# Four phases in one program without barriers, rows handed over by halves, and bn_aggr in the layer norm

## What was changed

All four phases are in one `Block`, so no barrier stands between them; only semaphores order the engines. The first half of the rows is scaled as soon as its statistics and its rows are there, and the second half is scaled inside the next phase (for moe0 into attention both are still scaled at the end). The next phase transposes and copies each half by itself and forms its first products by halves, in `up_first` for the experts; `half_ahead` puts the first half's products before the second half's transposes. ScalarE now takes both `x_high` casts and the copies to `xT`. The mean and the variance of a tile come from one `bn_aggr`, and one addition of epsilon remains. The zero products are changed to 1, 10 and 6 at the ends of the phases, with up to 4 (`pauses`) inside the next.

```diff
         self.nc.vector.bn_stats(self.stats[:, t, :], rows).then_inc(self.taken, 1)
-    def join(self, v, half):
+    def join(self, v, t):
+        v.wait_ge(self.taken, self.number * self.TAKEN + t + 1)
+        self.nc.vector.bn_aggr(self.mean_var[:, t, :], self.stats[:, t, :]).then_inc(self.joined, 1)
+    def finish(self, v, half):
         ts = slice(half * HTC, (half + 1) * HTC)
-        even, odd = self.stats[:, ts, 0:3], self.stats[:, ts, 3:6]
-        v.wait_ge(self.taken, self.number * self.TAKEN + (half + 1) * HTC)
-        self.nc.vector.tensor_tensor(self.sums[:, ts, :], even, odd, ALU.add)
-        self.nc.vector.tensor_tensor(self.gap[:, ts], even[:, :, 1], odd[:, :, 1], ALU.subtract).then_inc(self.settled, 1)
-    def square_gap(self, v, half):
-        ts = slice(half * HTC, (half + 1) * HTC)
-        v.wait_ge(self.settled, self.number * self.SETTLED + 2 * half + 1)
-        self.nc.vector.scalar_tensor_tensor(self.gap_square[:, ts], self.gap[:, ts], 0.25, self.gap[:, ts], ALU.mult,
-                                            ALU.mult)
-        self.nc.vector.tensor_scalar(self.inner[:, ts], self.sums[:, ts, 2], 1.0 / C, LN_EPS, ALU.mult,
-                                     ALU.add).then_inc(self.settled, 1)
-    def finish(self, v, half):
-        ts = slice(half * HTC, (half + 1) * HTC)
-        v.wait_ge(self.settled, self.number * self.SETTLED + 2 * half + 2)
-        self.nc.vector.tensor_tensor(self.var_eps[:, ts], self.inner[:, ts], self.gap_square[:, ts],
+        v.wait_ge(self.joined, self.number * self.JOINED + (half + 1) * HTC)
+        self.nc.vector.tensor_scalar(self.var_eps[:, ts], self.mean_var[:, ts, 1], LN_EPS, None,
                                      ALU.add).then_inc(self.variance_ready, 1)
-        self.nc.vector.tensor_scalar(self.mean[:, ts], self.sums[:, ts, 1], 0.5, None,
-                                     ALU.mult).then_inc(self.variance_ready, 1)
     def statistics_of_half(self, v, half, rows_of):
         for t in range(half * HTC, (half + 1) * HTC):
             self.take(t, rows_of(t))
-        self.join(v, half)
-        self.square_gap(v, half)
+        for t in range(half * HTC, (half + 1) * HTC):
+            self.join(v, t)
         self.finish(v, half)
     def statistics(self, v, rows_of):
         self.take(0, rows_of(0))
         self.take(1, rows_of(1))
+        self.join(v, 0)
+        self.join(v, 1)
         self.take(2, rows_of(2))
-        self.join(v, 0)
+        self.finish(v, 0)
         self.take(3, rows_of(3))
-        self.square_gap(v, 0)
-        self.join(v, 1)
-        self.finish(v, 0)
-        self.square_gap(v, 1)
+        self.join(v, 2)
+        self.join(v, 3)
         self.finish(v, 1)
     def on_pool(self, pool, half):
         ts = slice(half * HTC, (half + 1) * HTC)
-        pool.wait_ge(self.variance_ready, self.number * self.VARIANCE + 2 * half + 1)
+        pool.wait_ge(self.variance_ready, self.number * self.VARIANCE + half + 1)
         self.nc.gpsimd.tensor_tensor(self.rstd[:, ts], self.var_eps[:, ts], self.minus_half[:, ts],
                                      ALU.pow).then_inc(self.rstd_ready, 1)
     def scale(self, v, half):
         v.wait_ge(self.rstd_ready, self.number * self.RSTD + half + 1)
-        v.wait_ge(self.variance_ready, self.number * self.VARIANCE + 2 * half + 2)
+        v.wait_ge(self.joined, self.number * self.JOINED + (half + 1) * HTC)
         for t in range(half * HTC, (half + 1) * HTC):
             cols = slice(t * P, (t + 1) * P)
-            self.nc.vector.tensor_scalar(self.xn[:, cols], self.x[:, cols], self.mean[:, t:t + 1], self.rstd[:, t:t + 1],
+            self.nc.vector.tensor_scalar(self.xn[:, cols], self.x[:, cols], self.mean_var[:, t, 0:1], self.rstd[:, t:t + 1],
                                          ALU.subtract, ALU.mult).then_inc(self.normed, 1)
...
-        block = ctx.enter_context(nc.Block())
...
-            keep_busy(nc, ps_y, quiet, 12)
+            keep_busy(nc, ps_y, quiet, 1)
...
             gate_values(1)
             statistics(0)
             scale_values(1)
+            v.wait_ge(x_kept, 1)
+            following.scale(v, 0)
             statistics(1)
-            for b in range(2):
-                v.wait_ge(x_kept, b + 1)
-                following.scale(v, b)
+        return x_kept
...
-        ps_x = [ps_b[:, 0, 0:HT], ps_b[:, 1, 0:HT]]
-        block = ctx.enter_context(nc.Block())
+        ps_x = [ps_b[:, 0, 0:HT], ps_b[:, 3, 0:HT]]
...
             loads.wait(pe)
             for t in range(TC):
+                if t == HTC:
+                    keep_busy(nc, ps_b[:, 3, :], quiet, 1)
                 norm.wait_normed(pe, t + 1)
                 last = nc.tensor.transpose(ps_x_half[t // HTC][:, t % HTC * P:(t % HTC + 1) * P],
                                            norm.xn[:, t * P:(t + 1) * P], ident[:])
                 if t % HTC == HTC - 1:
                     last.then_inc(turned, 1)
-            pe.wait_ge(xT_ready, 2)
-            for s, at in enumerate((W_QP, W_KP)):
-                mm(ps_a[:, s, :], w[:, at:at + P], xT[:], start=True, stop=True).then_inc(phase_done, 1)
+            for half in range(2):
+                pe.wait_ge(xT_ready, half + 1)
+                cols = slice(half * HT, (half + 1) * HT)
+                for s, at in enumerate((W_QP, W_KP)):
+                    last = mm(ps_a[:, s, cols], w[:, at:at + P], xT[:, cols], start=True, stop=True)
+                    if half:
+                        last.then_inc(phase_done, 1)
...
-            keep_busy(nc, ps_b[:, 3, :], quiet, 14)
+            keep_busy(nc, ps_b[:, 1, :], quiet, 6)
...
             v.wait_ge(turned, 2)
+            v.wait_ge(xT_ready, 1)
             nc.vector.tensor_copy(xT[:, HT:], ps_x_half[1]).then_inc(xT_ready, 1)
...
             following.statistics(v, new_rows)
-            for half in range(2):
-                v.wait_ge(x_kept, half + 1)
-                following.scale(v, half)
+            v.wait_ge(x_kept, 1)
+            following.scale(v, 0)
+        return x_kept
...
-def moe_phase(nc, phase, rows, experts, norm, following=None, stacks=None, output=None):
+def moe_phase(nc, block, phase, rows, experts, norm, kept, pauses, half_ahead=False, following=None, stacks=None, output=None):
...
+        halves = [slice(0, HT), slice(HT, T)]
...
                 for k in range(HC):
                     mm(ps_h[e % 2][:, k, :], experts.w1_high[:, part(k)], x_high[:], start=True, stop=False)
                     mm(ps_h[e % 2][:, k, :], experts.w1_low[:, part(k)], x_high[:], start=False, stop=False)
-                if e == 0:
-                    pe.wait_ge(x_low_ready, 1)
                 for k in range(HC):
                     last = mm(ps_h[e % 2][:, k, :], experts.w1_high[:, part(k)], x_low[:], start=False, stop=True)
                 last.then_inc(up_done, 1)
+            def turn(half):
+                for t in range(half * HTC, (half + 1) * HTC):
+                    norm.wait_normed(pe, t + 1)
+                    last = nc.tensor.transpose(ps_xn[half][:, t % HTC * P:(t % HTC + 1) * P], norm.xn[:, t * P:(t + 1) * P],
+                                               ident[:])
+                last.then_inc(turned, 1)
+            def up_first(half):
+                part = lambda k: slice(k * P, (k + 1) * P)
+                cols = halves[half]
+                pe.wait_ge(x_high_ready, half + 1)
+                for k in range(HC):
+                    mm(ps_h[0][:, k, cols], experts.w1_high[:, part(k)], x_high[:, cols], start=True, stop=False)
+                    mm(ps_h[0][:, k, cols], experts.w1_low[:, part(k)], x_high[:, cols], start=False, stop=False)
+                pe.wait_ge(x_low_ready, half + 1)
+                for k in range(HC):
+                    last = mm(ps_h[0][:, k, cols], experts.w1_high[:, part(k)], x_low[:, cols], start=False, stop=True)
+                if half:
+                    last.then_inc(up_done, 1)
...
-            for t in range(TC):
-                norm.wait_normed(pe, t + 1)
-                last = nc.tensor.transpose(ps_xn[t // HTC][:, t % HTC * P:(t % HTC + 1) * P], norm.xn[:, t * P:(t + 1) * P],
-                                           ident[:])
-                if t % HTC == HTC - 1:
-                    last.then_inc(turned, 1)
-            up(0)
-            pe.wait_ge(xT_ready, 1)
+            spare = ps_h[1][:, 1, :]
+            turn(0)
+            keep_busy(nc, spare, rows.quiet, pauses[0])
+            if half_ahead:
+                up_first(0)
+                turn(1)
+            else:
+                turn(1)
+                up_first(0)
+            keep_busy(nc, spare, rows.quiet, pauses[1])
+            up_first(1)
+            pe.wait_ge(xT_ready, 2)
...
-                keep_busy(nc, ps_h[1][:, 1, :], rows.quiet, 17)
+                keep_busy(nc, spare, rows.quiet, 10)
...
                 act.wait_ge(up_done, e + 1)
```

(75 more changed lines are left out.)

## The computation

```python
def reference(...):
    def _L0_attn_a_ref(x, ...):                     # 16 heads of 8
...
        m = jnp.tanh(xxx @ time_maa_w1).reshape(Bc, Tc, 5, TM_DIM)
        m = jnp.einsum('btfe,fec->fbtc', m, time_maa_w2)
        xw = x + xx * (time_maa_w + mw)             # and xk, xv, xr, xg alike
        r = xr @ W_r                                # and k, v
        g = jax.nn.silu(xg @ W_g)
        w = time_decay + jnp.tanh(xw @ time_decay_w1) @ time_decay_w2
        y = _wkv6(r, k, v, w, time_faaaa)           # scan over the tokens
...                                                 # yn: y normalised by head
        return yn * g @ W_o

    def _L0_attn_b_ref(x, ...):                     # causal softmax attention
...
        scores = scores_dot + lam * scores_phase
        scores = jnp.where(causal[None, None], scores, -jnp.inf)
        attn = jax.nn.softmax(scores, axis=-1)
        out = jnp.einsum('bhij,bjhd->bihd', attn, v).reshape(b, s, d)
        return out @ Wo

    def _L0_ffn_ref(x, router_w, w1, w2):           # two of eight experts
        logits = tokens @ router_w.T
        topv, topi = jax.lax.top_k(logits, K)
        w = jax.nn.softmax(topv, axis=-1)
...
        for e in range(n_experts):
            h = jax.nn.gelu(tokens @ w1[e].T, approximate=False)
            out = out + gate[:, e:e + 1] * (h @ w2[e].T)
        return out
    x = L0_attn_a_x                                 # (8, 512, 128) float32
    x = x + _L0_attn_a_ref(_layernorm(x), ...)
    x = x + _L0_ffn_ref(_layernorm(x), ...)
    x = x + _L0_attn_b_ref(_layernorm(x), ...)
    x = x + _L0_ffn_ref(_layernorm(x), ...)
    return x
```

## Where the time went without the edit

| | before |
|---|---|
| time, median of 3 runs | 203.21 us (202.54 to 203.43) |
| profiled execution: time / span of its slowest core | 203.2 us / 201.2 us |
| busy, share of the span | PE 93%, DVE 57%, ACT 38%, POOL 19% |
| instructions on PE, DVE | 1166, 323 |
| TensorE clock granted, 0 to 84 us | 1.00 |
| TensorE clock granted, 84 to 104 / 104 to 120 / 120 to 201 us | 0.86 / 0.75 / 0.81 |

### Profiler output for the unedited kernel

The page is one execution under the profiler, slowest core; times in us unless marked ns, Lnnn a source line. Parts: engine busy times, 40 slices in busy tenths (PEclk is TensorE's granted clock), DMA queues, the critical chain, the costliest instruction groups (busy, mean ns, idle before and its releaser), DMA issues. The chain is left out here.

```text
span 201.2 us, 3097 instructions; the slowest of 8 cores (199.0 to 201.2 us)
## 1 busy us (share of the span) xinstructions
PE 186.9 (93%) x1166; PEld 117.1 (58%) x1173; DVE 114.2 (57%) x323; ACT 76.1 (38%) x118; POOL 38.0 (19%) x59
## 2 busy tenths in 40 slices
PE   7889999987999999699999899998999898999995
PEld 2356554573898995343643354543433556999994
DVE  4648989945634248477668766767210364442234
ACT  2134276342342340397420263636236312424220
POOL 1111789714100002210000013131313020000000
PEclk9999999999999999998888678888888888888888
DMA  4999100000000000000000000000000000000001
GB/s 82 225 314 328 51 3 0 0 0 0 3 0 3 3 0 0 2 0 0 3 0 0 3 0 0 0 5 0 3 0 0 3 0 0 0 0 3 0 0 52
DMA packets 2750, 5.48 MB, mean 27 GB/s; under 512 B 816, under 2 KB 1712, under 8 KB 2480
## 3 DMA queue, kind: packets, MB, share of 16 engines
q1 hardware_dynamic: 2736, 5.29, 9.1%
HBM read 5.02 MB, written 0.26 MB: 26 GB/s over the span
## 5 line engine op out<-in xcount | busy, mean ns | idle before, releaser
L1267 ACT ACTIVATE attn_probs<-attn_ps_b 128x1024 f32<-128x1024 f32 (+1 forms) x24 | 20.7, 881 | 32.9 <-PE attn_ps_b L1097 32.8
L1696 DVE SCALAR_TENSOR_TENSOR x_rows<-moe_ps_y,moe_gate,x_rows 128x128 f32<-128x128 f32 x58 | 16.3, 343 | 28.3 <-PE moe_ps_y L1593 28.3
L1593 PEld LDWEIGHTS moe_ps_y<-experts_in_w,moe_hidden 128*128 128x128 f32 x232 | 30.4, 207 | 1.1
L1593 PE MATMUL moe_ps_y<-experts_in_w,moe_hidden 128*128 128x128 f32 x232 | 30.4, 291 | 0.0
L1369 DVE TENSOR_REDUCE attn_maxima<-attn_ps_a 128x2 f32<-128x768 f32 (+6 forms) x23 | 21.3, 946 | 11.1 <-PE attn_ps_a L1086 11.1
L1627 ACT ACTIVATE moe_hidden<-moe_ps_h 128x1024 f32<-128x1024 f32 x16 | 16.3, 1022 | 28.9 <-PE moe_ps_h L1583 28.9
L1097 PE MATMUL attn_ps_b<-attn_with_max,attn_keys 32*128 32x512 f32 (+3 forms) x128 | 25.0, 559 | 1.3 <-ACT attn_probs L1267 1.3
L1086 PE MATMUL attn_ps_a<-attn_keys,attn_queries 32*128 32x512 f32 (+3 forms) x104 | 22.4, 577 | 0.7 <-DVE attn_with_max L1375 0.7
L1346 POOL TENSOR_SCALAR_AFFINE_SELECT attn_probs<-attn_probs 128x512 f32<-128x512 f32 x16 | 10.0, 638 | 56.1 <-ACT attn_probs L1267 56.1
L1578 PE MATMUL moe_ps_h<-moe_x_high,experts_w_high 128*128 128x512 f32 x32 | 14.6, 455 | 1.0 <-DVE moe_x_high L1701 1.0
L1097 PEld LDWEIGHTS attn_ps_b<-attn_with_max,attn_keys 32*128 32x128 f32 x128 | 10.5, 216 | 5.2 <-issue 3.8
(11 more groups left out here) (265 smaller groups left out, 295.3 us busy)
## 6 DMA issues: line engine op xcount, KB each, us to landing
experts_in_w<-in_w SPq DMA_DIRECT2D x2, 1024.0 KB, 11.8
sums_in_centred<-in_centred_sums SPq DMA_DIRECT2D x1, 512.0 KB, 7.8
mixing_in_w<-in_rwkv_weights SPq DMA_DIRECT2D x1, 416.0 KB, 5.9
attention_in_w<-in_attn_weights SPq DMA_DIRECT2D x1, 384.0 KB, 12.2
mixing_in_w<-in_rwkv_weights SPq DMA_DIRECT2D x1, 320.0 KB, 4.7
attention_in_consts<-in_attn_consts SPq DMA_DIRECT2D x1, 320.0 KB, 12.3
x_rows<-in_x SPq DMA_DIRECT2D x2, 128.0 KB, 2.1
mixing_in_spread<-in_selections SPq DMA_DIRECT2D x1, 256.0 KB, 7.0
```

The lines of the kernel that those rows point to most:

```text
L1267: fn(probs[:, g % BUFFERS, 2 * pair:2 * pair + 2, at:at + width], banks(("scores", n))[:, :, 0:width], ACT.Exp, scale=SCALE).then_inc(exp_ ...
L1593: last = mm(output_of(e, t), hidden[:, e % DEEP, of_hidden], w2[:, (e * HC + k) * C:(e * HC + k + 1) * C], start=(k == 0), stop=(k == HC - 1))
L1696: stt(x[:, cols], output_of(e, t), gate[:, e, t:t + 1], x[:, cols], ALU.mult, ALU.add).then_inc(added, 1)
```

## On the chip

Faster: a run takes 8.1% less time than it did.

The changed kernel took 186.75 us (186.7 to 186.8), the kernel before 203.18 us (202.54 to 203.43) beside it; the ratio is 0.919, 95% interval 0.917 to 0.921. That is 16.4 us, against 5.7 forecast. These two numbers do not stand under the same clock: in the profiled execution of the kernel before the granted clock fell behind 88 us, and the other executions timed here took as long, but in most later ones, timed with the experiments, it did not fall. There the kernel before took 189.17 us, the changed one 186.61 us, ratio 0.987 (0.984 to 0.990).

The account below looks back on a forecast made before the run. TensorE, busy 93% of the span, was taken to set the pace, with gains at the handovers. 1.8 + 2.0 + 2.2 + 0.3 = 6.3 us, less 0.6, gave 197.5 us, range 195.8 to 200.0.

Parts of the forecast that it names:

- the term for the clock: Whole kernel: 0.6 us off the gain, for ScalarE's extra copies and a possible small fall of the second half's 0.81 clock.
- second and third handovers: Moe0 to attention: about 2.0 us saved as the first half crosses during the second's scaling; attention to moe1: 2.2 us.
- The first handover: Rwkv to moe0: first half's work done before the second half arrives, so the first GELU starts about 1.8 us earlier.
- The 0.3 us at the start: Start of the kernel: the shorter statistics were allowed a gain of 0.3 us.
- The opposite case: Behind each handover: fewer zero products halve the clock for 4 us, costing 6 to 8 us, ending near 204.5; slower 0.05.

## Review

### Why the prediction was wrong

**The main cause of the measured 16.4 us is the granted clock, not the handovers.** In the kernel before, as first timed, all eight cores ran at 1.00 up to 88 us, with TensorE busy for 4.00 of the last 4.00 us, and at 0.81 from there on; the changed kernel kept 1.00 there. With rows of x in place of the zeros in its filling products, the kernel before ran at 1.00, and it then goes from the first tanh of attention to the first GELU of moe1 in 75.2 us (83.53 to 158.72) and not 85.75 (83.82 to 169.57), and from there to the end in 27.5 and not 31.6 us. That is 10.6 + 4.1 = 14.7 us on the slowest core, of which some 1.2 us are the short drop to 0.50 that this core alone had at 113 us: three others took 84.5 to 84.6 us for the first of the two stretches. Timed again, the kernel before without any edit took 188.64 and 189.17 us, 14.5 and 14.0 us less than at first, and beside the latter the changed kernel took 186.61 us. Where the kernel before does not fall the change is thus worth 2.6 us, and 1.8 us against the seven executions (median 188.40 us) in which it had no shorter drop either.

**The step that failed is the term for the clock.** The prediction read 0.81 as a property of the kernel that a denser program could only make worse, and took 0.6 us off its gain for it and for ScalarE's copies. It did not belong to every execution: of 35 executions of the kernel before 11 had a fall on some cores (three of them judged by their time alone), and 24 took 188.1 to 190.5 us. So its base held some 14 us that no edit had to earn, and that put the time outside its range.

**The second and third handovers were sized rightly.** For moe0 to attention 2.0 us were forecast; between cores that ran at 1.00 throughout, the stretch from moe0's first GELU to attention's first tanh went from 32.01 to 30.04 us, 1.97. For attention to moe1 2.2 us were forecast; the stretch to moe1's first GELU went from 75.19 to 72.89 us, 2.30. Other cores that kept 1.00 show the same stretches within 0.1 us. The missing barrier, the crossing by halves and, at the third, the earlier scaling give this together; these runs do not part them.

**The first handover gave less, because of a new wait.** 1.8 us were forecast. The last products of rwkv in the kernel before, in the changed kernel (core 4), and in the changed kernel with GpSimd's filling of `attn_v_ones` moved behind VectorE's scaling:

```profile
44.94 0.71 PE L555 MATMUL rwkv_ps_v<-mixing_in_w,rwkv_z 128*128 128x128 f32 x4 [0.60 <-DVE rwkv_z L807]
...
44.64 0.71 PE L535 MATMUL rwkv_ps_v<-mixing_in_w,rwkv_z 128*128 128x128 f32 x4 [0.38 <-DVE rwkv_z L787]
...
44.81 0.71 PE L535 MATMUL rwkv_ps_v<-mixing_in_w,rwkv_z 128*128 128x128 f32 x4 [0.59 <-DVE rwkv_z L787]
```

The first GELU of moe0 starts at 51.82, 50.87 and 49.80 us, so 6.88 us behind them, then 6.23, then 4.99; other cores of the same runs differ by 0.02 us at most where the clock was at 1.00. The handover gave 0.65 us, and 1.9 with the filling moved. Without the barrier GpSimd fills `attn_v_ones` while VectorE scales the second half, and the scaling takes 1.80 us in place of 0.60; with the filling moved it took 0.60 again. The prediction let the engines overlap without asking what GpSimd would now run beside VectorE.

**The 0.3 us at the start did not show.** The first layer norm, from its first `bn_stats` to the end of its scaling, shrank from 3.96 us (core 0 before) to 3.13 (core 4 after): two `bn_aggr` and one addition stand in place of six small operations for each half (not five, as the kernel before was described). But rwkv's last product starts at 44.52 us before and 44.55 after, as medians of eight cores that lie up to 0.9 and 1.4 us apart. What takes the gain up on the way stays open.

**The opposite case that the prediction named came true, at one handover.** It said that fewer zero products might let the clock fall to half behind the handovers, which would cost some 6 to 8 us in all, and took the clock at the handovers before as 1.00; at the third it stood at 0.81. The drop came in moe0 alone, on four to eight of the cores by their mean clocks (one is enough, as the slowest core counts), behind the 1.31 us in which TensorE stood waiting for the blocked scaling. Six more zero products there took it away and gave 3.1 us (186.61 to 183.48). In the kernel before, taking its 12 zero products from the same place cost 3.7 us (188.64 to 192.31).

**The sum.** With the collision and the drop both removed the kernel took 182.21 us against 188.64 us, 6.4 us under the kernel before, where the terms of the prediction had added up to 6.3: 1.9, 2.0 and 2.3 us at the handovers, and nothing that shows at the start. That the total comes so near is in part luck, as one of its terms did not come. As the change stands, 0.65 + 1.97 + 2.30 us less the 3.2 us that the drop costs leave 1.7, near the 1.8 measured.

**What stays open** is why the clock fell in some executions and not in others, and whether the change makes that rarer. The executions were timed in four sets, and the kernel before fell in four of four, one of seven, none of 17 and six of seven. In the first and the last of these sets, where it fell in ten of eleven, the kernels beside it fell in one of 16: the changed kernel in none of four, with rows of x in its filling products in none of four, with the hole in moe0 filled by such rows as well in one of four (205.31 us), and the kernel before with rows in its filling products in none of four. So it is not shown that the change has no part in keeping the clock up, and the 14 us may be a gain wherever the kernel before falls; but the last of these kernels has the old handovers with their barriers, and it did not fall either. Nor does the drop in moe0 decide: none of 24 executions of kernels that drop to half clock there fell later, but that last kernel has no such drop.

### What to carry to other kernels

Before a sum is made from a trace, read the granted clock by stage and core, and ask whether the same kernel also runs without the fall; a base taken at 0.81 hides a time that no edit has to earn. When a barrier goes, list what every engine will now run beside the engine on the critical path, GpSimd's memory fills above all, and move what can wait. Where filling products are cut, look at each hole that is left on TensorE ahead of dense work: one of 1.3 us cost 3.1 us here, and a few zero products paid for themselves. One more such place is left here, in attention: on core 7 of the kernel before with rows in its filling products TensorE was busy for 0.74 us of two (108 to 110 us), the clock then fell to 0.50 for some 3 us, and that core's span was 187.8 us where the other seven had 185.9 to 186.4. Core 1 of the changed kernel shows the same at 104 to 110 us.

### What the runs showed of the hardware

- GpSimd's memset of 128x2048 held up VectorE's scaling of two 128x128 tiles from 0.60 to 1.80 us, while the memset took 1.81 us with or without it. The Trainium skill, "SBUF — State Buffer", section "SBUF: two separate sides", has GpSimd and VectorE share one pair of ports under an exclusive lock: of a GpSimd instruction and a VectorE instruction in a two-port mode, whichever starts first holds the pair for its whole length, and the other is blocked. The trace agrees as far as it goes, since the memset starts first, at 47.54, and the scaling's 1.80 us end at 49.49, behind the memset's end at 49.35; no row shows the mode that the scaling ran in.
- The granted clock stood at 0.81, between its two levels of 1.2 and 2.4 GHz, behind 88 us on all eight cores in the first profile (core 0 with a stretch of 0.50 in between), and in other executions it fell on two or four cores only. The Trainium skill, "TensorE: Matmul & The Clock Gate", section "Seeing it yourself", tells of a peak-current limit that takes a whole die to 13/16 of the clock. The size agrees, 0.81; in the execution of 202.00 us, though, cores 0 and 1 had a mean of 0.894 while cores 2 and 3 of the same die had 1.00, and the measurement decides.
- The same wait of TensorE did not bring half clock on every core: in one execution all eight waited 1.30 to 1.32 us at the start of moe0, six then showed 0.50, and cores 1 and 4 kept 1.00. Which cores dropped changed from one execution of the same program to the next: by their mean clocks all eight in an execution of 186.50 us, and four of them in one of 186.52 us.
